# Whole float32 projections in one multiplication, with the normalisation spread over three engines

**Trace summary.** How to read it: one execution, slowest core, us unless ns; L and a number is a source line. 1 busy time by engine, 2 the same in 40 slices (tenths; PEclk the granted TensorE clock), 3 DMA queues, 4 the chain that set the end, 5 groups by cost and what they waited for, 6 DMA issues and landing times. The chain is left out here.

```text
span 4652.8 us, 121302 instructions
## 1 busy us (share of the span) xinstructions
PE 4122.8 (89%) x35360; PEld 3284.5 (71%) x35360; DVE 3103.8 (67%) x10981; ACT 3231.0 (69%) x6214; POOL 1889.9 (41%) x3120
## 2 busy tenths in 40 slices
PE   6999999999999999997999669999769995799997
PEld 4666666666666666665777569989657784799986
DVE  4555555555555555555999408887979992388888
ACT  4666666666666666665999537667769993477776
POOL 4333333333333333332444204454544440155555
PEclk9999999999999999998999789999989997899999
DMA  4555555555555555554777779999337776799973
GB/s 107 142 144 144 142 142 143 144 145 145 143 142 143 144 145 144 144 142 109 215 227 217 218 281 312 311 310 313 118 114 220 233 248 229 286 319 317 313 251 116
DMA packets 663122, 910.16 MB, mean 196 GB/s; under 512 B 49056, under 2 KB 413088, under 8 KB 658848
## 3 DMA queue, kind: packets, MB, share of 16 engines
q1 hardware_dynamic: 662944, 908.26, 65.3%
HBM read 471.87 MB, written 234.88 MB: 152 GB/s over the span
## 5 line engine op out<-in xcount | busy, mean ns | idle before, releaser
L248 DVE TENSOR_REDUCE at_row_max<-at_bank_s 128x2 f32<-128x512 f32 x1024 | 671.7, 677 | 843.6 <-PE at_bank_s L363 817.3
L312 ACT ACTIVATE at_pT<-at_bank_sT 128x512 f32<-128x512 f32 x1024 | 609.6, 595 | 129.4 <-PE at_bank_sT L375 110.0
L211 POOL TENSOR_TENSOR at_x_bias<-at_x_res,at_proj_bias 128x256 f32<-128x256 f32 x256 | 187.3, 732 | 1024.0 <-DMA at_x_res<-in_x 1016.7
L375 PE MATMUL at_bank_sT<-at_packed 128*128 128x256 f32 x2048 | 480.9, 316 | 0.0
L363 PE MATMUL at_bank_s<-at_packed 96*128 96x256 f32 x2048 | 400.4, 297 | 6.4 <-DMA at_packed<-at_parts 4.6
L216 POOL TENSOR_SCALAR at_xn<-at_x_in,at_mean_var,at_rstd 128x128 f32<-128x128 f32 x512 | 404.4, 799 | 0.5
L375 PEld LDWEIGHTS at_bank_sT<-at_packed 128*128 128x128 f32 x2048 | 310.9, 190 | 106.5 <-issue 106.3
L363 PEld LDWEIGHTS at_bank_s<-at_packed 96*128 96x128 f32 x2048 | 295.6, 190 | 113.3 <-issue 104.8
L324 ACT ACTIVATE at_parts<-at_bank_kq 128x1024 fp32r<-128x1024 f32 x256 | 262.2, 1024 | 128.8 <-PE at_bank_kq L410 128.8
L341 ACT ACTIVATE at_zT<-at_bank_T,at_one_col 128x256 f32<-128x256 f32 x256 | 121.3, 474 | 302.0 <-PE at_bank_T L446 302.0
L706 ACT ACTIVATE pi_xn<-pi_x_in,pi_rstd_shift 128x128 f32<-128x128 f32 x512 | 296.0, 589 | 22.0 <-POOL pi_rstd_shift L620 22.0
(11 more groups left out here) (206 smaller groups left out, 11292.4 us busy)
## 6 DMA issues: line engine op xcount, KB each, us to landing
at_packed<-at_parts SPq DMA_DIRECT2D x1024, 192.0 KB, 3.3
ab<-po_ab_out SPq DMA_DIRECT2D x16, 4096.0 KB, 23.3
to_a_in<-ab SPq DMA_DIRECT2D x128, 512.0 KB, 5.8
to_b_in<-ab SPq DMA_DIRECT2D x128, 512.0 KB, 6.6
ab<-pi_ab_out SPq DMA_DIRECT2D x16, 4096.0 KB, 23.4
ti_a_in<-ab SPq DMA_DIRECT2D x128, 512.0 KB, 5.8
ti_b_in<-ab SPq DMA_DIRECT2D x128, 512.0 KB, 6.7
at_x_in<-in_x SPq DMA_DIRECT2D x256, 128.0 KB, 2.9
```

What stands on the lines that cost most here:

```text
L211: nc.gpsimd.tensor_tensor(x_bias[b][:], x_res[b][:], proj_bias[:].rearrange("p (a c) -> p a c", a=1).to_broadcast([P, QT, D]), ALU.add).th ...
L248: nc.vector.tensor_reduce(row_max[s.buf(0)][:, :, h], bank_s[h % 2][:].rearrange("p (t k) -> p t k", t=QT), AX_X, ALU.max).then_inc(row_ma ...
L312: nc.scalar.activation(pT[s.buf(-1)][pair][:, t, :, :].rearrange("p h q -> p (h q)"), bank_sT[t][:], ACT.Exp, scale=SCALE).then_inc(p_set, 1)
L375: last = nc.tensor.matmul(bank_sT[t][:, i * T:(i + 1) * T], packed[b][:, h, KEYS, t * P:(t + 1) * P], packed[b][:, h, QUERIES, :], start=T ...
```

**Starting point.**

| | value |
|---|---|
| time, median of 3 runs | 4658.23 us (4652.24 to 4668.85) |
| profiled execution, its own time | 4654.56 us |
| its span in the profile | 4652.8 us |
| PE (TensorE) busy | 4122.8 us (89%) |
| DVE (VectorE) busy | 3103.8 us (67%) |
| ACT (ScalarE) busy | 3231.0 us (69%) |
| POOL (GpSimd) busy | 1889.9 us (41%) |
| granted TensorE clock, mean | 0.97 of full speed |

**Task.**

```python
def _tri_mul(z, outgoing, ln_in_w, ln_in_b, w_ag, b_ag, w_ap, b_ap, w_bg, b_bg, w_bp, b_bp, ...):
    zn = _layer_norm(z, ln_in_w, ln_in_b)
    a = jax.nn.sigmoid(zn @ w_ag + b_ag) * (zn @ w_ap + b_ap)
    b = jax.nn.sigmoid(zn @ w_bg + b_bg) * (zn @ w_bp + b_bp)
    if outgoing:
        p = jnp.einsum('bijc,bkjc->bikc', a, b)
    else:
        p = jnp.einsum('bjic,bjkc->bikc', a, b)
    p = _layer_norm(p, ln_out_w, ln_out_b) @ w_z + b_z
    g = jax.nn.sigmoid(zn @ w_g + b_g)
    return p * g
```

**Patch.** Weights and transposed tokens stay whole float32, with one product for each tile instead of three; the lower part and its subtraction go. Of the four tiles of a group, ScalarE normalises the first two, VectorE the third and GpSimd the fourth. The buffers of `rstd_shift` go from two to four, and what waited for `xn_set` waits for three semaphores.

```diff
-        w_hi, w_lo = sb("w_hi", [P, NW], F32R), sb("w_lo", [P, NW], F32R)
-        rstd_shift = [sb(f"rstd_shift{i}", [P, 2, GI]) for i in range(2)]
+        rstd_shift = [sb(f"rstd_shift{i}", [P, 2, GI]) for i in range(4)]
-        zT_hi, zT_lo = ([sb(f"{n}{i}", [P, GI, P], F32R) for i in range(2)] for n in ("zT_hi", "zT_lo"))
+        zT = [sb(f"zT{i}", [P, GI, P]) for i in range(2)]
+        ACT_TILES, DVE_TILE, POOL_TILE = range(2), 2, 3
...
 # GpSimd, in a slot
+                    if s.has(3):
+                        pool.wait_ge(shift_set, s.group(4))
+                        if s.has(1):
+                            pool.wait_ge(zT_done, s.group(2))
+                        if not s.has(5):
+                            normalise()
                     if s.has(5):
                         pool.wait_ge(mean_set, s.group(6))
                         nc.gpsimd.tensor_tensor(var_eps[b][:], mean_var[b][:, :, 1], eps[:], ALU.add).then_inc(eps_set, 1)
+                        if s.has(3):
+                            normalise()
                         pool.wait_ge(eps_set, s.group(6))
-                        if s.has(3):
-                            pool.wait_ge(xn_set, s.group(4))
+                        if s.has(1):
+                            pool.wait_ge(xn_by_act, s.group(2))
+                            pool.wait_ge(xn_by_dve, s.group(2))
...
 # VectorE, in a slot
-                    if s.has(1):
-                        dve.wait_ge(hi_set, s.group(2))
...
-                        nc.vector.scalar_tensor_tensor(out=zT_lo[b][:].rearrange("p a b -> p (a b)"), in0=bank_T[b][:], scalar=1.0,
-                                                       in1=zT_hi[b][:].rearrange("p a b -> p (a b)").bitcast(F32), op0=ALU.add, op1=ALU.subtract).then_inc(lo_set, 1)
...
+                        if s.has(1):
+                            dve.wait_ge(zT_done, s.group(2))
+                        nc.vector.tensor_scalar(xn[b][:, DVE_TILE, :], x_in[s.x_buf(3)][:, s.x_pos(3) * GI + DVE_TILE, :],
+                                                rstd_shift[b4][:, 0, DVE_TILE:DVE_TILE + 1], rstd_shift[b4][:, 1, DVE_TILE:DVE_TILE + 1],
+                                                ALU.mult, ALU.add).then_inc(xn_by_dve, 1)
...
 # ScalarE, in a slot
-                        if s.has(3):
+                        if s.has(3) and tile in ACT_TILES:
...
-                        nc.scalar.activation(zT_hi[b][:].rearrange("p a b -> p (a b)"), bank_T[b][:], ACT.Identity, bias=one_col[:, 0:1]).then_inc(hi_set, 1)
+                        nc.scalar.activation(zT[b][:].rearrange("p a b -> p (a b)"), bank_T[b][:], ACT.Identity, bias=one_col[:, 0:1]).then_inc(zT_set, 1)
...
 # TensorE, in a slot
-                            nc.tensor.matmul(bank_ab[tile][:], zT_hi[b][:, tile, :], w_hi[:], start=True, stop=False)
-                            nc.tensor.matmul(bank_ab[tile][:], zT_hi[b][:, tile, :], w_lo[:], start=False, stop=False)
-                            nc.tensor.matmul(bank_ab[tile][:], zT_lo[b][:, tile, :], w_hi[:], start=False, stop=True).then_inc(ab_done, 1)
+                            nc.tensor.matmul(bank_ab[tile][:], zT[b][:, tile, :], w[:], start=True, stop=True).then_inc(ab_done, 1)
```

More of the change, by code:

```diff
@@ L506, in triangle_projections @@
         x_loaded, ab_stored = ([sem(f"{n}{i}") for i in range(2)] for n in ("x_loaded", "ab_stored"))
-        stats_set, mean_set, eps_set, rstd_set, scaled_set, shift_set, xn_set, zT_done, hi_set, lo_set, ab_done, sig_set, ab_set, tokens_set = (sem(n) for n in (
-            "stats_set", "mean_set", "eps_set", "rstd_set", "scaled_set", "shift_set", "xn_set", "zT_done", "hi_set", "lo_set", "ab_done", "sig_set", "ab_set", "tokens_set"))
+        stats_set, mean_set, eps_set, rstd_set, scaled_set, shift_set, zT_done, zT_set, ab_done, sig_set, ab_set = (sem(n) for n in (
+            "stats_set", "mean_set", "eps_set", "rstd_set", "scaled_set", "shift_set", "zT_done", "zT_set", "ab_done", "sig_set", "ab_set"))
+        xn_by_act, xn_by_dve, xn_by_pool = sem("xn_by_act"), sem("xn_by_dve"), sem("xn_by_pool")
+        ACT_TILES, DVE_TILE, POOL_TILE = range(2), 2, 3
         class Slot:
@@ L587, in _ @@
                 for n in range(2, LOADS):
-                    sp.wait_ge(xn_set, (n - 1) * GX)
+                    sp.wait_ge(xn_by_act, (n - 1) * GX)
+                    sp.wait_ge(xn_by_dve, (n - 1) * GX)
+                    sp.wait_ge(xn_by_pool, (n - 1) * GX)
                     load(n)
@@ L608, in slot, with normalise @@
                 def slot(s):
+                    def normalise():
+                        b, b4 = s.x_pos(3) % 2, s.x_pos(3) % 4
+                        nc.gpsimd.tensor_scalar(xn[b][:, POOL_TILE, :], x_in[s.x_buf(3)][:, s.x_pos(3) * GI + POOL_TILE, :],
+                                                rstd_shift[b4][:, 0, POOL_TILE:POOL_TILE + 1], rstd_shift[b4][:, 1, POOL_TILE:POOL_TILE + 1],
+                                                ALU.mult, ALU.add).then_inc(xn_by_pool, 1)
+                    if s.has(3):
[4 more added lines that the diff above has]
+                            normalise()
@@ L609, in slot @@
                     if s.has(5):
-                        b = s.x_pos(5) % 2
+                        b, b4 = s.x_pos(5) % 2, s.x_pos(5) % 4
                         pool.wait_ge(mean_set, s.group(6))
                         nc.gpsimd.tensor_tensor(var_eps[b][:], mean_var[b][:, :, 1], eps[:], ALU.add).then_inc(eps_set, 1)
+                        if s.has(3):
+                            normalise()
                         pool.wait_ge(eps_set, s.group(6))
-                        if s.has(3):
-                            pool.wait_ge(xn_set, s.group(4))
@@ L616, in slot @@
-                        nc.gpsimd.tensor_tensor(rstd_shift[b][:, 0], var_eps[b][:], half_neg[:], ALU.pow).then_inc(rstd_set, 1)
+                        if s.has(1):
+                            pool.wait_ge(xn_by_act, s.group(2))
+                            pool.wait_ge(xn_by_dve, s.group(2))
+                        nc.gpsimd.tensor_tensor(rstd_shift[b4][:, 0], var_eps[b][:], half_neg[:], ALU.pow).then_inc(rstd_set, 1)
                         pool.wait_ge(rstd_set, s.group(6))
-                        nc.gpsimd.tensor_tensor(mean_scaled[b][:], mean_var[b][:, :, 0], rstd_shift[b][:, 0], ALU.mult).then_inc(scaled_set, 1)
+                        nc.gpsimd.tensor_tensor(mean_scaled[b][:], mean_var[b][:, :, 0], rstd_shift[b4][:, 0], ALU.mult).then_inc(scaled_set, 1)
@@ L619, in slot @@
                         pool.wait_ge(scaled_set, s.group(6))
-                        nc.gpsimd.tensor_tensor(rstd_shift[b][:, 1], zero[:], mean_scaled[b][:], ALU.subtract).then_inc(shift_set, 1)
+                        nc.gpsimd.tensor_tensor(rstd_shift[b4][:, 1], zero[:], mean_scaled[b][:], ALU.subtract).then_inc(shift_set, 1)
                 all_slots(slot)(pool)
@@ L643, in slot @@
                         last.then_inc(stats_set, 1)
-                    if s.has(1):
-                        b = s.x_pos(1) % 2
-                        dve.wait_ge(hi_set, s.group(2))
-                        if s.has(-1):
-                            dve.wait_ge(ab_done, s.group(0) * GI)
-                        nc.vector.scalar_tensor_tensor(out=zT_lo[b][:].rearrange("p a b -> p (a b)"), in0=bank_T[b][:], scalar=1.0,
-                                                       in1=zT_hi[b][:].rearrange("p a b -> p (a b)").bitcast(F32), op0=ALU.add, op1=ALU.subtract).then_inc(lo_set, 1)
                     if s.has(0):
@@ L659, in slot @@
                         columns = slice(at, at + GI) if isinstance(at, int) else bass.ds(at, GI)
-                        nc.vector.tensor_copy(tokens_v[:, :, columns], rstd_shift[s.x_pos(3) % 2][:]).then_inc(tokens_set, 1)
+                        nc.vector.tensor_copy(tokens_v[:, :, columns], rstd_shift[b4][:])
+                        if s.has(1):
[3 more added lines that the diff above has]
+                                                ALU.mult, ALU.add).then_inc(xn_by_dve, 1)
                     if s.has(5):
@@ L684, in prepare_weights @@
                     nc.vector.tensor_tensor(w[:], bank_ab[0][:], w_part[:], ALU.add).then_inc(w_set, 1)
[L685 to L688, removed]
                 all_slots(slot, prepare_weights)(dve)
@@ L699, in normalise @@
                     def normalise(tile):
-                        if s.has(3):
-                            b = s.x_pos(3) % 2
+                        if s.has(3) and tile in ACT_TILES:
+                            b, b4 = s.x_pos(3) % 2, s.x_pos(3) % 4
                             if tile == 0:
@@ L706, in normalise @@
                             done = nc.scalar.activation(xn[b][:, tile, :], x_in[s.x_buf(3)][:, s.x_pos(3) * GI + tile, :], ACT.Identity,
-                                                        bias=rstd_shift[b][:, 1, tile:tile + 1], scale=rstd_shift[b][:, 0, tile:tile + 1])
```

(19 more changed lines are left out.)

**Predicted.** The prediction took TensorE to bound the two projection stages: 256 groups, each 0.84 us longer, give +215 us, less 20 us of waits leaves +195, so 4855 us, range 4815 to 4890.

**Outcome.** The edit cost 3.0% of the run time.

The changed kernel took 4800.20 us (median of 4 runs, 4799.71 to 4802.93) against 4661.14 us of the kernel before on the same chip: 139 us longer, ratio 1.030, 95% interval 1.028 to 1.032. The forecast was 4855 us with a range of 4815 to 4890; the direction was right, the size was not. The kernel before was measured again beside the experiments, with medians of 4662.0 us (14 runs, 4652.2 to 4675.0) and 4658.9 us (7 runs); each experiment is compared with its own.

A forecast was written before the change was run, and what follows sets the result against it.

The forecast's parts named there:

- The whole product costs 0.87 to 0.96 us, taken as 0.89, and a group becomes 3.86 us: Projection stages, TensorE: one whole float32 product of 512 columns takes 0.89 us against 0.685, making a group 0.84 us longer.
- A group takes 3.02 us before, from one subtraction to the next: Projection stages before the change: a group of four tiles repeats every 3.02 us, with TensorE's multiplications and transposes running without gap.
- One tile at 0.685 us: TensorE before the change: one tile's three reduced-form multiplications take 0.685 us, so four tiles take about 2.74 us.
- the longer groups were put at 215 us: Both projection stages: 256 groups, each 0.84 us longer, add 215 us.
- Some waits shrink behind the slower TensorE, 20 us: Waits inside the projection stage (3.34 against 3.02 us a group) should shrink; 20 us given back, leaving +195.
- the stage's mean of 3.34 us: Mean time of a group over the whole projection stage before the change, 3.34 us, longer than the steady 3.02.
- 26.9 us of TensorE waiting for the gated product: Projection stage before the change: TensorE sat idle 26.9 us waiting for the gated product.
- TensorE bounds the stage before: In steady state TensorE bounds the two projection stages, its multiplications and transposes running without a gap.
- Relief of ScalarE and VectorE is worth nothing, GpSimd has room: Projection stages: work removed or moved on ScalarE, VectorE and GpSimd stays below 3.86 us a group, so the relief is worth nothing.
- about 800 ns: Projection stages: the one normalisation GpSimd gains takes about 800 ns, on top of 1.6 us of chained small operations.

**Why the forecast had the direction and missed the size.**

The main cause: the whole float32 product of 512 columns holds TensorE 0.858 us where three reduced ones held it 0.685 us, four times a group. That lengthens the group from 3.19 to 3.87 us and costs 174 us over both stages. 33 us come back because the longer group hides waits, loads of `x` that came late above all. With the product alone, and the normalisation left on ScalarE, the kernel took 4795.1 us, the same as the full change (4800.2); with one reduced product in its place in the changed kernel (the lower parts left out) a group fell to 2.69 us and the kernel took 4580.5 us.

Point by point:

- "The whole product costs 0.87 to 0.96 us, taken as 0.89, and a group becomes 3.86 us." Near enough, with some luck: the product took 0.858 us, just under the stated bounds, and the transposes 0.44 us where 0.3 was put, and the two misses cancel to 3.87 us. The products of 128 and 256 columns elsewhere in the kernel were a good guide to one of 512.
- "A group takes 3.02 us before, from one subtraction to the next." This is the step that failed: a group took 3.19 us. The number was the distance between two subtractions on VectorE just after a stall (3.02 to 3.04 us there). VectorE had fallen behind and was catching up at the pace of its own work. In the same stretch ScalarE's copies stood 3.17 us apart and TensorE's transposes 3.18 us, and over undisturbed groups all of them 3.19 us. One tile at 0.685 us was right, but the rest of a group on TensorE is 0.45 us and not 0.3 (0.36 us from the start of the transposes to the first product, and a first tile longer by 0.09 us): 2.74 + 0.45 is 3.19. So the longer groups were put at 215 us where they cost 174: 41 of the 55 us by which the forecast was too long. Nearly all of the rest is the waits of the next point.

The catching up on the timeline of the kernel before: VectorE's statistics after the stall and two subtractions, then ScalarE's copies, then TensorE's transposes:

```profile
2295.62 0.87 DVE L642 BATCH_NORM_STATS2 po_stats<-po_x_in 128x6 f32<-128x128 f32 x4 [2.61 <-issue]
2296.41 0.67 DVE L649 SCALAR_TENSOR_TENSOR po_zT_lo<-po_bank_T,po_zT_hi 128x512 fp32r<-128x512 f32 x1
2299.45 0.67 DVE L649 SCALAR_TENSOR_TENSOR po_zT_lo<-po_bank_T,po_zT_hi 128x512 fp32r<-128x512 f32 x1
```

```profile
2298.08 0.70 ACT L722 ACTIVATE po_zT_hi<-po_bank_T,po_one_col 128x512 fp32r<-128x512 f32 x1
2301.25 0.73 ACT L722 ACTIVATE po_zT_hi<-po_bank_T,po_one_col 128x512 fp32r<-128x512 f32 x1
```

```profile
2300.34 0.60 PE L744 MATMUL po_bank_T<-po_ident,po_xn 128*128 128x128 f32 x4
...
2303.52 0.60 PE L744 MATMUL po_bank_T<-po_ident,po_xn 128*128 128x128 f32 x4
```

- "Some waits shrink behind the slower TensorE, 20 us." Right in kind and too small: 33 us. The forecast compared the stage's mean of 3.34 us with 3.02, but named no cause for the difference and so could not say how much of it would go. It also read 26.9 us of TensorE waiting for the gated product; that is 13.2 us of the products and 13.7 us of the operand loads, much the same idle time seen twice. About 20 of the 33 us are loads of `x` that came late. The load that refills one of the two buffers of `x` waits until the last group in it is normalised, and VectorE wants its first tiles seven groups later. That is 22 us at 3.19 us a group and 27 us at 3.87. Two store issues of 4096 KB each leave together every 16 groups, and each landed 23.3 us after its issue (median, kernel before); at the 297 GB/s of a stretch with the DMA engines full (share 1.03) the two take about 28 us, an estimate from these rows, and a load of 2 MB that falls beside them comes late. Starting the loads earlier in the kernel before took it from 4662.0 to 4635.3 us and its two stages from 852.6 to 832.9 us; the same edit on the changed kernel changed nothing that the intervals can tell (1.029 against 1.030). That the other 13 us went because VectorE and ScalarE can make a pause good when a group takes 3.87 us, and hardly can at 3.19 us, is argued from their own paces (3.03 and 3.17 us a group) and was not shown by itself. What is left, 10 us in both stages, has in it the pauses that the profile puts down to issue, which are in both kernels.
- "TensorE bounds the stage before." Only just. With a third of its products left out, the kernel before still took 3.17 us a group (4636.8 us), with ScalarE busy 25.00 of 25 us. A forecast on this footing would have been far off for a change that only made TensorE faster; for one that made it slower the near tie did not matter.
- "Relief of ScalarE and VectorE is worth nothing, GpSimd has room." This held: with all four normalisations left on ScalarE the kernel took 4795.1 us, no more than with them shared. The sharing with the three products kept cost 11 us (4673.0 against 4662.0), because VectorE's round grew from 3.03 to 3.29 us. In the changed kernel it is free, since VectorE loses its subtraction.

**What to carry to other kernels.**

When several engines look fully busy, take the step of a stage from many undisturbed repetitions of one instruction, and add up the terms of the limiting engine to see that they give the same; the distance right after a stall is the speed of whichever engine is catching up. Compare the step with the stage's mean and put a name to the difference before pricing a change: a wait for a buffer whose lead is counted in groups goes away when the groups become longer and grows when they become shorter (VectorE's waits for loads in the first projection stage: 15.7 us at 3.19 us a group, none at 3.87, 45.9 us at 2.69). And three cheap products that emulate a whole float32 one were the faster form here, where TensorE is the limit: they save 0.17 us of 0.86 a tile.

**What the runs showed that was not expected.**

- One reduced product of 512 columns steps at 0.228 us when each has a new stationary operand, and a quarter of the whole product is 0.2145 us. The loads of the stationary operand were busy 20.77 of 25 us before and 12.22 of 25 us after; whether they are what stretches the reduced product was not tried.
- GpSimd normalises a tile of 128 x 128 in 448 ns here (`mult`, `add`), where in the attention stage of the same kernel such an operation (`subtract`, `mult`) took 799 ns on the same shape. The forecast had taken about 800 ns; it did not matter, and the reason was not looked for.
- A wait of TensorE could cost more than its own length. In the kernel before one group took 7.44 us, from transposes at 2384.07 to transposes at 2391.51 us, and so 4.25 us more than 3.19. TensorE's gap was 2.6 us of it. The products behind it then started 0.43 us apart and not 0.23, with a mean granted clock of 0.66 from 2388 to 2392 us (a stretch that holds both levels, 2.4 and 1.2 GHz), which is the other 1.6 us. From 2392 us on the clock was 1.00 again. In the changed kernel, which did not idle there, it was 1.00 from 2375 to 2400 us. The first and the eighth product behind the gap, then the stretch:

```profile
2387.06 0.64 PE L751 MATMUL po_bank_ab<-po_w_hi,po_zT_hi 128*128 128x512 f32 x1 [2.39 <-DVE po_ab_out L633]
...
2390.06 0.63 PE L752 MATMUL po_bank_ab<-po_w_lo,po_zT_hi 128*128 128x512 f32 x1
```

```profile
2388.00:2392.00 4.00, 4.00 (x16) 3.20 (x15) 3.12 (x15) 2.52 (x8) 1.61 (x4) 0.66 0.00 0
```
